# Latent attention: the sine rotations of two slots taken from VectorE and given to ScalarE and GpSimd

**Profile.** The page is one execution under the profiler, slowest core; times in us unless marked ns, Lnnn a source line. Parts: engine busy times, 40 slices in busy tenths (PEclk is TensorE's granted clock), DMA queues, the critical chain, the costliest instruction groups (busy, mean ns, idle before and its releaser), DMA issues. The chain is left out here.

```text
span 297.1 us, 4723 instructions; the slowest of 8 cores (294.4 to 297.1 us)
## 1 busy us (share of the span) xinstructions
PE 260.1 (88%) x1593; PEld 187.9 (63%) x1593; DVE 207.3 (70%) x592; ACT 134.1 (45%) x260; POOL 107.9 (36%) x129
## 2 busy tenths in 40 slices
PE   8699898879986999999999798789979998879960
PEld 3364898667753888888888583446556564545550
DVE  3897558998775887878887766779947660045662
ACT  2395075355523547265375770411036547713500
POOL 3382058747770353535313240784323001110200
PEclk9979999999999999899999979999979999979995
DMA  7999992000000000000000000079863000000001
GB/s 167 313 324 317 313 336 86 2 2 0 2 0 1 2 0 1 2 0 0 2 1 0 2 1 0 0 179 224 215 153 86 2 1 4 0 2 0 0 2 44
DMA packets 8478, 20.72 MB, mean 70 GB/s; under 512 B 1504, under 2 KB 2288, under 8 KB 8320
## 3 DMA queue, kind: packets, MB, share of 16 engines
q1 hardware_dynamic: 7664, 19.24, 22.5%
q10 hardware_dynamic: 784, 1.12, 1.6%
HBM read 13.73 MB, written 0.26 MB: 47 GB/s over the span
## 5 line engine op out<-in xcount | busy, mean ns | idle before, releaser
L105 PE MATMUL bank<-ballast 128*128 128x512 bf16 x173 | 46.0, 407 | 3.5 <-DVE own_la_latent_peak L1517 1.8
L941 PE MATMUL bank<-own_w_raw,own_ffn_product 128*128 128x128 f32 x256 | 36.4, 291 | 2.2 <-ACT Z L988 2.2
L941 PEld LDWEIGHTS bank<-own_w_raw,own_ffn_product 128*128 128x128 f32 x256 | 35.0, 205 | 4.5 <-issue 2.6
L1037 POOL TENSOR_TENSOR own_ffn_product<-own_ffn_silu,own_ffn_raised 128x512 f32<-128x512 f32 x12 | 15.4, 1284 | 55.1 <-ACT own_ffn_raised L1004 54.7
L105 PEld LDWEIGHTS bank<-ballast 128*128 128x128 bf16 x173 | 17.2, 105 | 23.4 <-issue 9.5
L1517 DVE TENSOR_REDUCE own_la_latent_peak<-bank 128x1 f32<-128x512 f32 (+3 forms) x44 | 26.8, 639 | 7.0 <-PE bank L1362 6.6
L1476 ACT ACTIVATE own_la_prob<-bank 128x512 f32<-128x512 f32 (+1 forms) x44 | 23.2, 559 | 17.5 <-PE bank L1386 11.9
L912 PE MATMUL bank<-XT_high,own_w_high 128*128 128x512 f32 x64 | 28.6, 447 | 2.7 <-ACT own_ffn_silu L998 1.3
L998 ACT ACTIVATE own_ffn_silu<-bank 128x512 f32<-128x512 f32 x32 | 18.7, 601 | 20.1 <-PE bank L912 19.7
L912 PE MATMUL bank<-XT_high,own_w_low 128*128 128x512 f32 x64 | 25.6, 400 | 0.0
L912 PE MATMUL bank<-XT_low,own_w_high 128*128 128x512 f32 x64 | 25.4, 397 | 0.0
(11 more groups left out here) (352 smaller groups left out, 580.8 us busy)
## 6 DMA issues: line engine op xcount, KB each, us to landing
own_w_raw<-in_ffn_w SPq DMA_DIRECT2D x8, 768.0 KB, 23.6
own_la_stack<-own_la_parts SPq DMA_DIRECT2D x20, 128.0 KB, 2.4
own_la_stack<-Z SPq DMA_DIRECT2D x20, 128.0 KB, 2.4
X<-in_x SPq DMA_DIRECT2D x8, 256.0 KB, 6.5
Z<-in_folds SPq DMA_DIRECT2D x1, 1216.0 KB, 14.6
latent_pack<-in_latent SPq DMA_DIRECT2D x1, 784.5 KB, 16.6
experts_pack<-in_experts SPq DMA_DIRECT2D x1, 642.0 KB, 17.1
w_queries<-in_queries SPq DMA_DIRECT2D x1, 524.0 KB, 9.1
```

The source lines that it names most:

```text
L105: self.nc.tensor.matmul(bank[:, :], self.ballast[:, 0:P], self.ballast[:, :], start=True, stop=True)
L941: last = nc.tensor.matmul(bank[Y][:, t * P:(t + 1) * P], product[n % RING][:, t * P:(t + 1) * P], down[:, e, c, :], start=(c == 0 and t == ...
L1037: nc.gpsimd.tensor_tensor(product[n % RING][:, :], silu[n % DEEP][:, :], raised[k % 2][:, :], ALU.mult)\
```

**Starting point.**

- time, median of 3: 298.2 us
- profiled execution: 298.68 us, span of its slowest core 297.1 us
- spans of the 8 cores: 294.4 to 297.1 us
- PE busy (share of the span): 260.1 us (88%)
- DVE busy: 207.3 us (70%)
- ACT busy: 134.1 us (45%)
- POOL busy: 107.9 us (36%)
- slots 2 and 3: about 199 to 219 us of the span

**Reference program.**

```python
q_lat = q @ q2l_w.T + q2l_b
k_lat = k @ kv2l_w.T + kv2l_b
v_lat = v @ kv2l_w.T + kv2l_b
q_lat = q_lat * cos + _rotate_half(q_lat) * sin
k_lat = k_lat * cos + _rotate_half(k_lat) * sin
q_for_k = q_lat @ wqk_w.T + wqk_b
att = jnp.einsum('bhql,bhkl->bhqk', q_for_k, k_lat) * L ** (-0.5)
att = jnp.where(causal[None, None], att, -jnp.inf)
att = jax.nn.softmax(att, axis=-1)
y_lat = jnp.einsum('bhqk,bhkl->bhql', att, v_lat)
```

**Change tried.** In slots 2 and 3, for n = 1 and 3 (the sine products), ScalarE copies the projection out of PSUM with the bias added (`lifted`), and GpSimd multiplies it with the sine. The VectorE instruction for these two is left out. TensorE's wait for the PROJ bank is for the lift where there was one. The waits for the products are counted anew for each engine.

```diff
+    lifted = [sb(f"lifted{i}", [P, T]) for i in range(2)]
...
+    by_pool = lambda g, n: g >= NG // 2 and n % 2 == 1
...
# GpSimd
+                def rotate(i):
+
+                    n = 2 * i + 1
+                    wait_read(pool, g, n)
+                    nc.gpsimd.tensor_tensor(rope[:, n, :], lifted[i][:, :], w["sin"][:, :], ALU.mult).then_inc(S["roped_by_pool"], 1)
...
                     if maximizes:
-                        wait(pool, "roped", 4 * (u + 4) + 2)
+                        rotate(0)
+                        wait_rotated(pool, g, 0)
+                        wait_rotated(pool, g, 1)
                         wait(pool, "mixed", u + 4)
                         nc.gpsimd.tensor_tensor(qr[:, :], rope[:, 0, :], rope[:, 1, :], ALU.add).then_inc(S["q_summed"], 1)
...
-                        wait(pool, "roped", 4 * (u + 4) + 4)
+                        rotate(1)
+                        wait_rotated(pool, g, 2)
+                        wait_rotated(pool, g, 3)
                         wait(pool, "k_low", u + 4)
                         nc.gpsimd.tensor_tensor(kr[:, :], rope[:, 2, :], rope[:, 3, :], ALU.add).then_inc(S["k_summed"], 1)
...
# TensorE, project(n)
-                    wait(pe, "roped", 4 * (u + 4) + n - 1)
+                    if g or n >= 2:
+                        wait_read(pe, *(rotations[4 * g + n - 2]))
...
# TensorE, value()
-                    wait(pe, "roped", 4 * (u + 4) + 4)
+                    wait_read(pe, g, 3)
...
# ScalarE, in the loop over j, ahead of the copy of the turned maxima and of the split of the query
+                    if projects and maximizes and j in (3, 7):
+                        n = j // 2
+                        wait(act, "projected", 4 * (u + 4) + n + 1)
+                        if g > NG // 2:
+                            act.wait_ge(S["roped_by_pool"], 2 * (g - NG // 2 - 1) + n // 2 + 1)
+                        i = n * NG + g
+                        a(lifted[n // 2][:, :], bank[PROJ[n % 2]][:, :], ACT.Identity, bias=p.latent_bias[:, i:i + 1]).then_inc(S["lifted"], 1)
...
# VectorE
-                    if projects and j in (1, 3, 5, 7):
+                    if projects and j in (1, 3, 5, 7) and not by_pool(g, j // 2):
```

More of the change, by code:

```diff
@@ L1178, in latent_attention @@
     S = {k: p.sem(f"{name}_{k}") for k in (
-        "framed", "valued", "vT", "v_turned", "projected", "roped", "q_summed", "k_summed", "mixed", "q_high", "q_low", "k_high", "k_low", *(f"stacked{x}_{h}" for x in range(2) for h in range(HG)),
+        "framed", "valued", "vT", "v_turned", "projected", "roped", "roped_by_pool", "lifted", "q_summed", "k_summed", "mixed", "q_high", "q_low", "k_high", "k_low", *(f"stacked{x}_{h}" for x in range(2) for h in range(HG)),
         "cut", "scored", "maxed", "split", "peak_turned", "peak_taken", "peak_placed", "shifted", "exped", "attended", "y_taken",
@@ L1209, in latent_attention, with wait_rotated, wait_read @@
     buffer = lambda g, attends: 0 if attends else g % 2
+    by_pool = lambda g, n: g >= NG // 2 and n % 2 == 1
+    rotations = [(g, n) for g in range(NG) for n in range(4)]
+    roped_before = lambda g, n: sum(not by_pool(*x) for x in rotations[:4 * g + n])
+    def wait_rotated(eng, g, n):
+        if by_pool(g, n):
+            eng.wait_ge(S["roped_by_pool"], sum(by_pool(*x) for x in rotations[:4 * g + n + 1]))
+        else:
+            eng.wait_ge(S["roped"], roped_before(g, n) + 1)
+    def wait_read(eng, g, n):
+        if by_pool(g, n):
+            eng.wait_ge(S["lifted"], sum(by_pool(*x) for x in rotations[:4 * g + n + 1]))
+        else:
+            eng.wait_ge(S["roped"], roped_before(g, n) + 1)
     def wait_head(eng, group, h):
@@ L1543, in slot @@
                     if projects and not maximizes and j == 8:
-                        wait(dve, "roped", 4 * (u + 4) + 4)
+                        wait_rotated(dve, g, 3)
                         wait(dve, "k_low", u + 4)
@@ L1547, in slot @@
                     if projects and not maximizes and j == 4:
-                        wait(dve, "roped", 4 * (u + 4) + 2)
+                        wait_rotated(dve, g, 1)
                         wait(dve, "mixed", u + 4)
```

**Effect.** New time over old: 1.0166, so slower.

The changed kernel takes 303.31 us (median of 4 runs, 302.25 to 303.79) against 298.1 us before (297.23 to 298.34): the ratio is 1.0166, with a 95% interval of 1.0129 to 1.0203. It is slower by 5.2 us.

A forecast was written before the change was run, and what follows sets the result against it. The prediction took VectorE to set the pace in slots 2 and 3, with TensorE nearly full. Slot 2 loses 3.0 us, slot 3 regains 0.8, a sum of +2.2 us: 300.4 us, range 298.0 to 301.8.

The forecast's parts named there:

- ScalarE is held by DMA issues when the lift is due: Slot 2: ScalarE issues four stacking DMAs from 200.65 to about 204.7 us, so the lift ends near 205.4, not 201.4.
- 3.3 us forecast: Slot 2, query's mix: lift 0.7, product 1.3 and sum 1.3 us in turn from 204.7 to 208.0 us, 3.3 us later.
- The 4.9 us behind "issue": One slot before slot 2: ScalarE's next activation stood 4.9 us behind "issue", taken as evidence that DMA issues hold ScalarE.
- The step that failed first: Slot 2: TensorE runs in order, last scores come behind the late mix, so the slot ends 3.0 us later.
- The second step that failed: Slot 3: ScalarE is free, the chain fits ahead of the mix; about 0.8 of 1.5 us freed on VectorE survives.
- The rival that the prediction named: Slots 2 and 3: ScalarE free soon after 200.65 us, some 0.6 us back each, 297.0 us; faster by over 0.2%: chance 0.18.
- The third step: Whole kernel: slot 2's 3.0 us loss less slot 3's 0.8 us gain; nothing behind slot 3 takes the sum back.
- forecast of 2.2: Slots 2 and 3 together: 3.0 - 0.8 = +2.2 us on the kernel's time.

**Why the prediction was wrong in size and right in direction.**

It said 300.4 us with a range up to 301.8; the kernel takes 303.31 us, against 298.1 us before. The loss is made in slot 2: the first lift finds ScalarE held by four DMA issues, TensorE waits for it, and on most cores TensorE's clock falls after that wait. Times in slot 2 are counted here from VectorE's split of the query of slot 1, its last instruction for that slot; a slot ends with VectorE's cast of the maxima. Means are over the 8 cores of one profiled execution.

**The cause is as predicted: ScalarE is held by DMA issues when the lift is due.** On the slowest core of the changed kernel ScalarE issues its four stacking DMAs from 198.51 to 202.41 us and lifts at 202.46. Lift, product and sum then take 3.49 us up to the mix, with 3.3 us forecast. The mix starts 9.14 us behind the split on the mean, where it was 6.05: 3.1 us late, with 3.3 us forecast. (The 4.9 us behind "issue" that the prediction took for such a hold a slot earlier were in part something else: the four issues of that slot took 3.38 us on that core, and ahead of them ScalarE waited for GpSimd.) With the lift put ahead of the same four issues, and the change otherwise whole, the mix was back at 6.05 us and the kernel took 298.0 us, 0.9982 of the kernel before on the same chip (0.9937 to 1.0027). With that one lift undone and the three others kept, the ratio was 0.9978 (0.9956 to 0.9999). The Trainium skill, page "Perfetto Trace Analysis", section "DMA Instruction — HWDGE (DVE, Sync)", says that such an issue is profiled until the sequencer is free for its next instruction. The trace agrees: 0.05 us lie between the end of the row of issues and the lift, on each of the 8 cores.

**The step that failed first: slot 2 ends 3.0 us later.** It ended 4.0 us later (14.23 us behind the split instead of 10.23, means). The forecast took for granted that the work behind the mix goes at its old pace: it had no term for the clock. But TensorE had stood idle, on the slowest core 1.70 us for the lift and 0.95 us for the query's sum, and there the granted clock fell to 0.5, which is 1.2 GHz, at 205.0 us, as the second of these waits began. It fell on seven of the eight cores, at 202.3 to 206.8 us. On six of them it read 0.50 to 0.63 from 206 to 209 us, and the mix took 2.07 or 2.08 us instead of 1.08. From the mix to the cast of the maxima these six took 5.36 or 5.37 us; core 4, whose clock had fallen earlier and was back at 205.7 us, took 4.38, and the one whose clock stayed at 1.00 took 4.11. With idle-time matmuls put into the two waits the clock stayed at 1.00 on all 8 cores and this part took 4.09 us on the mean, while the mix was as late as ever (9.23 us): so the late mix is not the clock's doing, and the long part behind it is. A forecast of idle time on TensorE needs a term for what the clock does next; here it was about 1.25 us per core that it hit.

**The second step that failed: 0.8 us come back in slot 3.** With the change in slot 3 alone, slot 3 took 9.76 us instead of 9.92. In the changed kernel it took 9.76 or 9.77 us on the four cores whose clock had stayed up or was back at least 2 us before the slot began, and 10.16 to 10.67 us on the four where it came back within 0.6 us of that moment, before or behind it; the mean rose to 10.09. Why the relief is worth so little is seen on core 3 of the changed kernel, at full clock:

```profile
211.48 0.69 ACT L1515 ACTIVATE own_la_lifted<-bank,latent_bias 128x512 f32<-128x512 f32 x1 [2.31 <-PE bank L1351]
...
213.66 1.29 POOL L1288 TENSOR_TENSOR own_la_qr<-Z 128x512 f32<-128x512 f32 x1
...
213.78 2.54 DVE L1553 TENSOR_REDUCE own_la_latent_peak<-bank 128x1 f32<-128x512 f32 x5
...
215.01 1.11 PE L1375 MATMUL bank<-own_la_qr,wqkT_scaled 128*128 128x512 f32 x2
...
217.22 0.69 DVE L1553 TENSOR_REDUCE own_la_latent_peak<-bank 128x2 f32<-128x512 f32 x1 [0.90 <-PE bank L1391]
```

VectorE runs ahead, is through with five maxima at 216.32 us, and then waits 0.90 us for a score that TensorE can form only behind the mix. The mix needs lift (211.48), product and sum, which ends at 214.95, and TensorE has its own work up to the mix at 215.01, with no idle time ahead of it: it starts 4.97 us behind the cast of slot 2, and before the change it started 5.16 us behind it. So VectorE was full, as the profile said, but TensorE's order with the mix in its middle was as tight. In slot 2 the same holds even when ScalarE is free: with the lift ahead of the issues the sum was over at 202.87 us on the slowest core and the mix started at 204.37, 6.06 us behind the split as before. Both slots together took 19.99 us instead of 20.15 (10.11 + 9.88 against 10.23 + 9.92, means). Taking 3.0 us of work from VectorE gives 0.16 us. The rival that the prediction named, a ScalarE soon free, 0.6 us back in each slot and 297.0 us, would have had its slots wrong too; the interval of the whole time is too wide to judge it. TensorE also runs idle-time matmuls of a fixed number in these slots (six of them, 1.46 us, early in slot 2); whether fewer would let more of the relief through was not tried.

Part of the relief is lost to something that the forecast had no term for. The products put off GpSimd's later work, and VectorE's small cast at the end of slot 2, 0.17 us long on every core before, took 0.76 to 1.10 us on all 8 cores with the first lift undone, as it ended only behind a GpSimd subtraction. Slot 3 took 9.96 us on the mean there, and gave nothing back.

**The third step: the time was summed for a typical core.** Slots 2 and 3 together took 4.2 us more on the mean. The mean span of the 8 cores rose by 2.1 us (295.56 to 297.70), near the forecast of 2.2, but by luck: two parts outside these slots came out shorter in that execution (up to the split by 0.8 us, behind slot 3 by 1.25 us). The metric is the slowest core. Over the four executions its span was 300.6 to 301.9 us, against 297.1 in the profiled one before. In the profiled execution after, the slowest core is one that pays at every place: 14.75 us in slot 2, 10.67 in slot 3 and 78.6 behind it, where cores whose clock stayed full at the start of the attention took 75.4 to 76.9 us. Slots 2 and 3 cost that core 5.4 us more than the slowest core of before (10.12 + 9.93); its span is only 3.5 us longer, as its split came 2.1 us earlier. Which cores lose their clock at the start of the attention differs from run to run, and why fewer did after the change than before is not settled.

**What to carry to other kernels.**



**What the runs showed of the hardware that was not expected.**

The granted clock fell on some cores and not on others after nearly the same idle time. On core 3 of the changed kernel TensorE waited 1.36 us for the lift and 0.94 us for the sum and kept its full clock; on core 1 it waited 1.17 and 0.93 us and fell to 0.5. With the change made in slot 3 alone, one core fell in slot 2, where it has no lift, after a wait of 1.07 us for a DMA, and its mix came 3.3 us late, as late as with the change.

Four DMA issues of the same shape held ScalarE for 3.17 us on one core of the changed kernel and for 4.53 us on another: the first took 0.59 to 0.61 us everywhere, the third and the fourth between 0.60 and 2.12 us.

A VectorE cast of 128x16 elements, 0.17 us on every core of the kernel before, took 0.76 to 1.10 us where it started while a GpSimd subtraction (128x512, two inputs) ran, and ended 0.03 or 0.04 us behind it, on all 8 cores of the run with the first lift undone. On one core of the run with the lift ahead of the issues it was VectorE's small subtraction that took 1.29 us beside GpSimd's, instead of 0.17.

Keeping the clock up in slot 2 did not decide what it did at the start of the attention: it was at 1.00 all through slot 2 with the lift ahead of the issues and with the first lift undone, and fell later on 6 cores in the one and on 2 in the other.
